# K stored once per head pair and multiplied in 64-row halves of the array, with the causal mask of the shifted scores applied by Pool

## The edit

`k_t` is stored once: the pair's two heads lie in the two 64-row halves, as they come out of the transpose. ACT copies one half of the pairs and DVE the other, where each copied one parity of every half. Matmuls of head h use rows 64 (h % 2) to 64 (h % 2) + 63 of `q_t` and `k_t`, with `tile_position` at that row. The mask of `score` needs the full 128-row identity, so it is built from two 64-row matmuls, the second with tables whose halves are swapped (`id_x`, `mask_qk_x`, filled by four DMAs in the start). The mask of `shifted` is no matmul any more: POOL overwrites the wrong side of the diagonal block of `probs` with zero after the exponential, and `values` waits for POOL there. POOL no longer clears `k_t` in the start.

```diff
-        k_t = [sb(f"k_t{i}", [P, 2, PAIRS, TOKENS], BF16) for i in range(2)]
+        k_t = [sb(f"k_t{i}", [P, PAIRS, TOKENS], BF16) for i in range(2)]
...
+            sp.wait_ge(consts, 1)
+            for whole, halves in ((id_b, id_x), (mask_qk, mask_qk_x)):
+                sp.dma_start(halves[0:ROWS, :], whole[ROWS:, :]).then_inc(swapped, 16)
+                sp.dma_start(halves[ROWS:, :], whole[0:ROWS, :]).then_inc(swapped, 16)
...
-                nc.gpsimd.memset(k_t[i][:, :, :, :], 0.0)
...
+                elif name == "shifted" and args[0] == 1 and args[2] == 1:
+
+                    layer, i, _ = args
+                    pool.drain()
+                    for half in range(2):
+                        buf, _, _, used = wide_of(now, ("shifted", layer, i, half))
+                        pool.wait_ge(wide_free[buf], used)
+                    add(credit[:, 2:3], eps[:, 0, 0:1], eps[:, 0, 0:1])
+                    c0 = P * (i % BLOCKS)
+                    diagonal = probs[:, i % RING, :, c0:c0 + P]
+                    nc.gpsimd.affine_select(out=diagonal, in_=diagonal, compare_op=ALU.is_ge, fill=0.0, base=0,
+                                            pattern=[[0, GROUP], [1, P]], channel_multiplier=-1).then_inc(masked, 1)
...
-                    if what == "k":
+                    if what == "k" and half == 0:
                         buf, full, _, _ = wide_of(now)
                         act.wait_ge(wide_full, full)
-                        nc.scalar.activation(flat(k_t[layer][0:ROWS, 0, 4 * half:4 * half + 4, :]),
-                                             flat(wide[buf][0:ROWS, :, :]).bitcast(BF16), ACT.Copy).then_inc(k_even[layer], 1)
+                        nc.scalar.activation(flat(k_t[layer][:, 0:4, :]), flat(wide[buf][:, :, :]).bitcast(BF16),
+                                             ACT.Copy).then_inc(wide_free[buf], 1)
...
-                    buf, full, _, _ = wide_of(now)
-                    dve.wait_ge(wide_full, full)
-                    if what == "q":
-                        ins = nc.vector.tensor_copy(flat(q_t[layer][:, 4 * half:4 * half + 4, :]), flat(wide[buf][:, :, :]).bitcast(BF16))
-                    else:
-                        ins = nc.vector.tensor_copy(flat(k_t[layer][ROWS:, 1, 4 * half:4 * half + 4, :]),
-                                                    flat(wide[buf][ROWS:, :, :]).bitcast(BF16))
-                    ins.then_inc(wide_free[buf], 1)
+                    if what == "q" or half == 1:
+                        buf, full, _, _ = wide_of(now)
+                        dve.wait_ge(wide_full, full)
+                        dst = q_t[layer] if what == "q" else k_t[layer]
+                        nc.vector.tensor_copy(flat(dst[:, 4 * half:4 * half + 4, :]),
+                                              flat(wide[buf][:, :, :]).bitcast(BF16)).then_inc(wide_free[buf], 1)
...
-                    ins = nc.tensor.matmul(score[buf][:, 0:width], q_t[layer][:, h // 2, P * qb:P * (qb + 1)],
-                                           k_t[layer][:, h % 2, h // 2, 0:width], start=True, stop=not layer)
+                    at = slice(ROWS * (h % 2), ROWS * (h % 2 + 1))
+                    ins = nc.tensor.matmul(score[buf][:, 0:width], q_t[layer][at, h // 2, P * qb:P * (qb + 1)],
+                                           k_t[layer][at, h // 2, 0:width], start=True, stop=not layer,
+                                           tile_position=(at.start, 0))
                     if layer:
-                        ins = nc.tensor.matmul(score[buf][:, P * qb:width], id_b[:, :], mask_qk[:, :], start=False, stop=True)
+                        for i, (one, mask) in enumerate(((id_b, mask_qk), (id_x, mask_qk_x))):
+                            ins = nc.tensor.matmul(score[buf][:, P * qb:width], one[at, :], mask[at, :], start=False, stop=i == 1,
+                                                   tile_position=(at.start, 0))
...
                     for k in range(2):
-                        ins = nc.tensor.matmul(wide[buf][:, k, c0:], k_t[layer][:, k, pair, P * kb:P * (kb + 1)],
-                                               q_t[layer][:, pair, c0:], start=True, stop=not layer)
-                        if layer:
-                            ins = nc.tensor.matmul(wide[buf][:, k, c0:c0 + P], id_b[:, :], mask_kq[:, :], start=False, stop=True)
+                        at = slice(ROWS * k, ROWS * (k + 1))
+                        ins = nc.tensor.matmul(wide[buf][:, k, c0:], k_t[layer][at, pair, P * kb:P * (kb + 1)],
+                                               q_t[layer][at, pair, c0:], start=True, stop=True, tile_position=(at.start, 0))
...
-                    written(now, ("shifted", layer, i, 0), ("shifted", layer, i, 1))
+                    if layer:
+                        pe.wait_ge(masked, now.seq(STEPS, i + 1))
+                    else:
+                        written(now, ("shifted", layer, i, 0), ("shifted", layer, i, 1))
```

More of the change, by code:

```diff
@@ L346, in program @@
         spare = room[:, NWT * P + 3 * D:]
-        mask_f = spare[:, 0:2 * P].rearrange("p (a n) -> p a n", a=2)
+        mask_f = spare[:, 0:P]
         gate_raw = spare[0:EXPERTS, 2 * P:3 * P]
@@ L364, in program @@
         mask_qk = sb("mask_qk", [P, P], BF16)
-        mask_kq = sb("mask_kq", [P, P], BF16)
+        id_x = sb("id_x", [P, P], BF16)
+        mask_qk_x = sb("mask_qk_x", [P, P], BF16)
         before = sb("before", [P, EXPERTS, EXPERTS])
@@ L368, in program @@
         eps = sb("eps", [P, 3, BLOCKS])
-        credit = sb("credit", [P, 4])
+        credit = sb("credit", [P, 5])
         def token_tile(name):
@@ L452, in program @@
         ktok_ready = [sem(f"ktok_ready{i}") for i in range(2)]
-        k_even = [sem(f"k_even{i}") for i in range(2)]
+        swapped = sem("swapped")
+        masked = sem("masked")
         max_ready = [sem(f"max_ready{i}") for i in range(2)]
@@ L542, in _ @@
             nc.gpsimd.memset(id_f[:, :], 0.0)
-            nc.gpsimd.memset(mask_f[:, :, :], 0.0)
+            nc.gpsimd.memset(mask_f, 0.0)
             nc.gpsimd.memset(before[:, :, :], 1.0)
@@ L550, in _ @@
                                     base=0, pattern=[[-1, P]], channel_multiplier=1)
-            nc.gpsimd.affine_select(out=mask_f[:, 0, :], in_=mask_f[:, 0, :], compare_op=ALU.is_ge, fill=MASKED,
+            nc.gpsimd.affine_select(out=mask_f, in_=mask_f, compare_op=ALU.is_ge, fill=MASKED,
                                     base=0, pattern=[[-1, P]], channel_multiplier=1)
-            nc.gpsimd.affine_select(out=mask_f[:, 1, :], in_=mask_f[:, 1, :], compare_op=ALU.is_ge, fill=MASKED,
-                                    base=0, pattern=[[1, P]], channel_multiplier=-1)
             nc.gpsimd.affine_select(out=before[:, :, :], in_=before[:, :, :], compare_op=ALU.is_gt, fill=0.0,
@@ L561, in _ @@
             nc.gpsimd.tensor_copy(id_b[:, :], id_f[:, :])
-            nc.gpsimd.tensor_copy(mask_qk[:, :], mask_f[:, 0, :])
-            nc.gpsimd.tensor_copy(mask_kq[:, :], mask_f[:, 1, :]).then_inc(consts, 1)
+            nc.gpsimd.tensor_copy(mask_qk[:, :], mask_f).then_inc(consts, 1)
             for i in range(2):
                 nc.gpsimd.memset(q_tok[i][:, :, :, :], 0.0)
-                nc.gpsimd.memset(k_t[i][:, :, :, :], 0.0)
                 nc.gpsimd.memset(v_one[i][:, :, :, :], 0.0)
@@ L728, in _ @@
             nc.vector.memset(credit[:, 0:1], 0.0).then_inc(score_free, 2)
-            nc.vector.memset(credit[:, 2:3], 0.0).then_inc(score_full, 2)
+            nc.vector.memset(credit[:, 4:5], 0.0).then_inc(score_full, 2)
             for u in range(1, W_SETUP, 2):
@@ L977, in _ @@
             pe.wait_ge(consts, 2)
+            pe.wait_ge(swapped, 16 * 4)
             def by_token(src, now):
@@ L990, in turn_read @@
                 pe.wait_ge(turn_free, now.count(first + 1, per))
-            shared = {}
             def written(now, *tasks, fill=False):
@@ L1007, in written @@
                     pe.wait_ge(wide_free[b], now.count(c, per))
-                if fill and buf in shared:
-                    pe.wait_ge(*shared.pop(buf))
                 return buf
@@ L1062, in part @@
                     ins.then_inc(wide_full, 1)
-                    if what == "k":
-                        shared[buf] = (k_even[layer], now.seq(2, half + 1))
                 elif name == "score":
@@ L1070, in part @@
                     if tile == 0:
-                        written(now, ("rows", layer, "k", 1), ("rows", layer, "q", 1))
-                        pe.wait_ge(k_even[layer], now.seq(2, 2))
+                        written(now, *(("rows", layer, what, half) for what in "qk" for half in range(2)))
                     buf, _, free = score_of(now)
                     pe.wait_ge(score_free, free)
-                    ins = nc.tensor.matmul(score[buf][:, 0:width], q_t[layer][:, h // 2, P * qb:P * (qb + 1)],
```

(9 more changed lines are left out.)

## What the kernel has to compute

```
x = layernorm(z)                              # (8, 512, 128), float32
# layer 0: 16 heads of 8
scores = einsum('bhqd,bhkd->bhqk', q, k) / 8 ** 0.5
out = einsum('bhal,bhlv->bhav', softmax(scores), v) ... @ w_proj + b_proj
# layer 1: 16 heads of 8
q, k = rms(heads(wq)), rms(heads(wk))
scores = where(tril, einsum('bhqd,bhkd->bhqk', q, k) * 8 ** -0.5, -inf)
x = x + einsum('bhqk,bhkd->bhqd', softmax(scores), v) ... @ wo.T     # then the experts
```

## The kernel as it stood

| what | value |
|---|---|
| time, median of 3 runs | 1524.98 us (1523.27 to 1529.34) |
| time of the profiled execution (span) | 1529.5 us |
| PE busy | 1221.3 us (80%), 8370 matmuls |
| DVE busy | 1005.2 us (66%) |
| ACT busy | 790.5 us (52%) |
| POOL busy | 189.4 us (12%) |
| chain that ended last | PE 41%, DVE 23%, issue 19%, ACT 8%, DVEq 6%, POOL 3% |
| `score` matmul, L1076 | x1024, 369.1 us busy |
| mask matmuls, L1079 and L1106 | x512 each, 113.1 and 105.1 us busy |
| `shifted` matmul, L1103 | x1024, 283.4 us busy |
| row maximum on DVE, L846 | x1024, 562.6 us busy |
| `k_t` from PSUM by ACT, L681 | 64x2048, x32, mean 1867 ns |
| `k_t` from PSUM by DVE, L836, between 400 and 1150 us | 64x2048, x16, mean 1228 ns |
| clearing `k_t` on POOL, L566 | x2, 13.9 us busy |

### Its profile

One profiled execution on the slowest core, in us unless ns is written; L12 is line 12 of the kernel. 1 busy time (PEld: TensorE's weight loads), 2 busy tenths in 40 slices (PEclk: granted clock), 3 DMA queues, 4 the chain that ended last, 5 costly groups with the idle time before them and its releaser, 6 DMA issues.

```text
span 1529.5 us, 24767 instructions
## 1 busy us (share of the span) xinstructions
PE 1221.3 (80%) x8370; PEld 612.5 (40%) x8370; DVE 1005.2 (66%) x2361; ACT 790.5 (52%) x916; POOL 189.4 (12%) x239
## 2 busy tenths in 40 slices
PE   1795689888787897878977887878978789878877
PEld 1333234433443434524444344434335244454544
DVE  1675878786487847786567865877467875754522
ACT  1274275546454683647545574546736476453252
POOL 8103001210030100210012100301002010110000
PEclk8599799989998999989999899989999899978688
DMA  2000000000000000000000000000000000000000
GB/s 67 8 1 8 0 1 1 9 0 1 9 1 8 1 1 9 8 1 1 1 9 8 1 1 9 8 1 1 1 9 1 1 1 1 8 1 1 7 1 7
DMA packets 12652, 8.19 MB, mean 5 GB/s; under 512 B 1129, under 2 KB 12526, under 8 KB 12526
## 3 DMA queue, kind: packets, MB, share of 16 engines
q1 hardware_dynamic: 12526, 6.50, 1.5%
HBM read 4.40 MB, written 2.10 MB: 4 GB/s over the span
## 4 chain that ended last, share of the span: by engine, by line
PE 41%; DVE 23%; issue 19%; ACT 8%; DVEq 6%; POOL 3%; POOLq 0%; DMA 0%; ACTq 0%
DVE neg_max L846 10%; PE score L1076 9%; PE pv L1118 7%; PE wide L1157 7%; DVEq L745 6%; PE wide L1103 5%; PE score L1169 4%; ACT probs L697 3%; PE turn L984 2%; ACT k_t L681 2%; PE wide L1060 1%; DVE x L947 1%; PE score L1079 1%; ACT room L719 1%; DVE bn L760 1%
## 5 line engine op out<-in xcount | busy, mean ns | idle before, releaser
L846 DVE TENSOR_REDUCE neg_max<-score 128x1 f32<-128x512 f32 (+3 forms) x1024 | 562.6, 586 | 239.4 <-PE score L1079 162.8
L697 ACT ACTIVATE probs<-wide 128x1024 f32<-128x1024 f32 (+3 forms) x512 | 430.9, 863 | 372.2 <-PE wide L1103 197.1
L1076 PE MATMUL score<-k_t,q_t 128*128 128x512 bf16 (+3 forms) x1024 | 369.1, 377 | 173.6 <-DVE neg_max L846 119.7
L1076 PEld LDWEIGHTS score<-k_t,q_t 128*128 128x128 bf16 x1024 | 100.8, 100 | 502.0 <-DVE neg_max L846 348.6
L1103 PE MATMUL wide<-q_t,k_t 128*128 128x512 bf16 (+3 forms) x1024 | 283.4, 349 | 15.4 <-ACT probs L697 6.4
L1118 PE MATMUL pv<-probs,v_one 128*32 128x512 f32 (+3 forms) x2048 | 241.8, 545 | 1.0 <-ACT probs L697 0.8
L1103 PEld LDWEIGHTS wide<-q_t,k_t 128*128 128x128 bf16 x1024 | 97.0, 100 | 97.4 <-ACT probs L697 29.1
L687 ACT ACTIVATE q_t<-turn 128x1024 bf16<-128x1024 bf16 x64 | 65.4, 1022 | 95.7 <-PE turn L1090 95.6
L1079 PE MATMUL score<-mask_qk,id_b 128*128 128x128 bf16 x512 | 113.1, 226 | 0.0
L1106 PE MATMUL wide<-mask_kq,id_b 128*128 128x128 bf16 x512 | 105.1, 226 | 0.0
L1157 PE MATMUL wide<-att_t,wt 128*128 128x512 f32 x144 | 76.0, 669 | 12.0 <-ACT k_t L681 6.8
(11 more groups left out here) (156 smaller groups left out, 1408.5 us busy)
## 6 DMA issues: line engine op xcount, KB each, us to landing
x<-in_L_attn_z_dram SPq DMA_DIRECT2D x8, 256.0 KB, 2.9
out_dram<-x SPq DMA_DIRECT2D x8, 256.0 KB, 2.3
room<-in_L_ffn_e_l_dram SPq DMA_DIRECT2D x2, 256.0 KB
room<-in_L_ffn_e_up_dram SPq DMA_DIRECT2D x2, 128.0 KB
room<-in_L_ffn_e_w_dram SPq DMA_DIRECT2D x2, 128.0 KB
room<-in_L_ffn_e_l_dram SPq DMA_DIRECT2D x2, 128.0 KB
room<-in_L_ffn_e_down_dram SPq DMA_DIRECT2D x2, 128.0 KB
room<-in_L_attn_w_qkv_dram SPq DMA_DIRECT2D x1, 192.0 KB
```

The source lines that it names most:

```text
L697: nc.scalar.activation(probs[:, i % RING, 2 * half:2 * half + 2, c0:], wide[buf][:, :, c0:], ACT.Exp).then_inc(wide_free[buf], 1)
L846: nc.vector.tensor_reduce(neg_max[:, layer, qb, h:h + 1], score[buf][:, 0:width], AX.X, ALU.max, negate=True).then_inc(score_free, 1)
L1076: ins = nc.tensor.matmul(score[buf][:, 0:width], q_t[layer][:, h // 2, P * qb:P * (qb + 1)], k_t[layer][:, h % 2, h // 2, 0:width], start= ...
```

## Timing with the edit

The edit cost 2.9% of the run time.

The changed kernel is slower: 1572.43 us median against 1524.12 us, ratio 1.0294 with a 95% interval of 1.0244 to 1.0344.

A forecast was written before the change was run, and what follows sets the result against it. It took TensorE as the busiest engine in attention, often waiting for DVE, and the start as on the whole path. 1525 us less 7.4 (start) and 24 (3 us per sequence) gave 1494 us, range 1465 to 1521.

The forecast's parts named there:

- The start: Start of the kernel: dropping Pool's clears of `k_t` frees Pool before DVE has the statistics, 7.4 us off the whole path.
- The overlap: Attention on TensorE: the two matmuls of a shifted pair sit in different row halves and overlap, 11.5 us per sequence.
- The switches: TensorE around transposes, projections and experts: some 70 new array-shape switches at 0.1 us, 7 us, part of it in waits.
- Pool's select: Attention: 512 elements in about a microsecond, two steps ahead of its reader, so it stays off the path.
- The step that failed: Attention on TensorE: 32 shifted pairs at 0.22 us and 32 at 0.14 us were counted as 11.5 us per sequence.
- strongest way to the other side: Halves don't overlap, 70 switches of 0.1 us plus late selects cost 5 us per sequence: 1558 us; slower overall 0.07.
- the halved copies of `k_t`: Attention copies: DVE loses two copies of 1.2 us, ScalarE two of 1.9 us.

## Afterwards

### Why the prediction was wrong

The main cause of the loss is TensorE's clock. The forecast of 1494 us counted every column at 2.4 GHz, in which the kernel before spent most of its time, and asked nowhere whether 64-row matmuls leave the clock as it is. They don't: the mean granted clock fell from 0.922 to 0.847 (medians), that is from 2 x 0.078 x 1521.8 = 237 to 2 x 0.153 x 1567.6 = 480 us at 1.2 GHz. With nothing changed but the rows of the even heads' matmuls, from 128 to 72, all the rest as before, the clock fell to 0.897 and the kernel took 1548.9 us, 24 us more. At most 4 of them have another source: after a 72-row matmul the next one starts some 4 ns later than after a 128-row one. That is 0.3 us for each us more at 1.2 GHz, and the executions of the kernel before, which differ among themselves in clock, give 0.30 too. At this price the 243 us more of the changed kernel are worth about 73 us, an estimate, against a measured loss of 45 us. By this estimate the kernel would have taken some 1496 us without them: the other terms of the forecast were off one by one, as below, but their sum came out nearly right, in part by luck.

Point by point:

- **The start: right.** The claim was 7.4 us from dropping the clears of `k_t`. Pool takes up the first statistics at 24.72 instead of 31.84 us: 7.1 us, and TensorE's first transpose comes 7.1 us earlier too.
- **The overlap: right in mechanism, too small.** The claim was that the two matmuls of a shifted pair overlap, 11.5 us per sequence or 92 us in all. Matmuls of different row halves do start 0.01 us apart or less, the scores overlap with the shifted ones too, and the trace has 131 us of overlap. Only part of it shows in the total. Putting the shifted pairs alone into halves, with 98 us of overlap, took 1547.4 us, 1.52% or 23 us more than before, where clock (351 - 237 = 114 us more at 1.2 GHz, 34 us), switches (847 at 0.045 us, 38 us) and select (5 us) make 77 us. The difference, some 54 us, is what the overlap gave back, an estimate.
- **The switches: right in size for TensorE.** The claim was some 70 per sequence at 0.1 us. The traces show 967 - 508 = 459 in all, 57 per sequence, and 0.1 us each. What they cost in the total was measured apart, by 512 one-column matmuls in the 64-row shape against the same ones in the full shape: 39 us for 878 switches, so some 21 us for 459.
- **Pool's select: nearly right.** The claim was that it stays off the path. The select in place of the mask matmuls, and nothing else, took the kernel to 1528.0 us, 0.36% or 5 us more.
- **The step that failed** is the one from columns to time: "32 pairs of 512 columns (0.22 us each) and 32 of 320 on average (0.14 us) are 11.5 us per sequence". It took the clock as given, a term that it put at nothing without a reason. The columns left, but those that stayed got slower, the untouched ones among them: eight `pv` matmuls of 512 columns took 1.93 us in a stretch where they had taken 1.06 us. The prediction's strongest way to the other side, 1558 us, came near the measured time by luck: by the halves not overlapping, which they do, and by late selects, which cost 5 us.

The sum of the estimates: 73 us for the clock, 21 for the switches, 5 for the select and 7 less in the start make 92 us; 45 were measured, so overlap and the halved copies of `k_t` gave back at least 47, and up to 73 if the 512 masks that the row-maximum scores gained cost their full 0.05 us each. The same prices on a kernel with next to no overlap: scores alone in halves lost 6.78% or 103 us. There 393 - 237 = 156 us more at 1.2 GHz (47 us) and 936 switches (42 us) make 89, and 512 more mask matmuls at 0.05 us each up to 26 more.

That the fall isn't a matter of gaps shows in the same kernel: PE was busy for 84% of the span instead of 80%, and the clock fell to 0.879. The falls of the two kernels that changed one kind of scores each, 0.043 and 0.035, add up to about the 0.075 of the whole change. The Trainium skill ("TensorE: Matmul & The Clock Gate", section "The HAM clock gate") says that a monitor sets TensorE's clock "based on how busy the PE has been recently", between the same two levels. The levels agree with the traces here; busy time alone doesn't tell which one is granted, since 17 us with PE busy for 15.57 of them ran at 0.50 in the changed kernel, and 10.60 us with 8.70 busy ran at 1.00 before.

The Trainium skill ("TensorEngine Tiling (Array Packing)", section "Key Properties") says that a change of tiling mode drains TensorE. The traces agree: 0.28 instead of 0.08 us from one full-shape matmul to the next when a 64-row one stands between them. Between 72 and 128 rows no such gap shows: 0.22 us after 512 columns either way.

The price of 0.3 us and the 0.045 us of a switch were measured on other kernels than the changed one, so its shares are estimates. What stays open besides: how much of the clock's fall with the shifted pairs comes from their fewer rows and how much from the columns that the overlap takes away. No kernel here had one without the other.

### What to carry to other kernels

Zero rows in a matmul cost next to no time (512 columns took 0.22 us with 72 and with 128 rows), but they can hold up TensorE's clock: before you cut the rows of a kernel that hovers between the two clocks, look at the granted clock, and price the change by an experiment that cuts rows and nothing else. Price the clock from executions of the same kind on both sides: one profiled execution can lie 0.01 beside the median of its kernel, as here with 0.915 against 0.922. Count the switches of the array's shape that a smaller tile brings among full-array work. A gain in columns is a gain in time only where the clock stays.

### What the hardware showed that I had not expected

- Contracting over 72 instead of 128 rows in half of the score and shifted matmuls, and nothing else, lowered the mean granted clock from 0.922 to 0.897 (medians) and cost 1.55%. The 56 rows left out had held zeros.
- Executions of one and the same kernel ranged from 0.912 to 0.927 in granted clock and from 1530 to 1511 us in span: 0.30 us for each us more at 1.2 GHz.
- TensorE was busy for 15.57 of 17 us in the changed kernel and stayed at 1.2 GHz; before, 10.60 us with 8.70 busy ran at 2.4 GHz.
- Two switches for a one-column matmul cost 0.2 us on TensorE; the same matmul in the full shape, 512 times, cost nothing measurable (ratio 1.0002).
